# The drain of slot attention into the FFN: slots in two banks, four tiles turned ahead of the router, one low half on VectorE

**Profile.** One profiled execution on the slowest core, in us unless ns is written; L12 is line 12 of the kernel. 1 busy time (PEld: TensorE's weight loads), 2 busy tenths in 40 slices (PEclk: granted clock), 3 DMA queues, 4 the chain that ended last, 5 costly groups with the idle time before them and its releaser, 6 DMA issues.

```text
span 698.7 us, 27782 instructions
## 1 busy us (share of the span) xinstructions
PE 597.3 (85%) x11916; PEld 537.8 (77%) x11916; DVE 598.6 (86%) x1406; ACT 474.2 (68%) x989; POOL 457.8 (66%) x420
## 2 busy tenths in 40 slices
PE   0476799996999799996999699996999899996896
PEld 0366799995788789995788699996688789985575
DVE  4777799998896899998896899998796999997565
ACT  2677567765898367665898367665888377664785
POOL 5343488886676488886677388886677388885121
PEclk9967999999899899999799999999799999999799
DMA  9955200004598800003497800003497300000000
GB/s 183 226 136 174 67 4 4 4 4 103 72 220 159 192 4 5 4 4 103 102 215 135 192 4 3 5 4 91 88 232 144 61 3 5 4 5 2 1 2 14
DMA packets 86854, 52.01 MB, mean 74 GB/s; under 512 B 75907, under 2 KB 80659, under 8 KB 86731
## 3 DMA queue, kind: packets, MB, share of 16 engines
q1 hardware_dynamic: 86731, 50.23, 33.9%
HBM read 30.29 MB, written 0.92 MB: 45 GB/s over the span
## 4 chain that ended last, share of the span: by engine, by line
DVE 41%; PE 25%; issue 15%; POOL 8%; ACT 7%; SPq 2%; DMA 2%; DVEq 0%; POOLq 0%; ACTq 0%
DVE score_ps L1311 9%; DVE soft L1306 5%; DVE top L1300 5%; PE score_ps L580 5%; DVE inv_sum L1358 5%; PE score_ps L569 3%; PE upd_ps L569 3%; POOL ctx_raw L1001 3%; DVE rden L1321 3%; PE score_ps L595 3%; DVE ctx_rows L1139 2%; POOL ctx_rstd L993 2%; DVE npre L1337 2%; DVE score_ps L1315 2%; DMA hidden<-in_ctx_dram 2%
## 5 line engine op out<-in xcount | busy, mean ns | idle before, releaser
L1058 POOL TENSOR_TENSOR attn<-soft,attn 125x672 f16<-125x672 f32 x96 | 140.8, 1468 | 43.0 <-ACT attn L868 43.0
L1074 POOL TENSOR_TENSOR soft<-soft,rden 125x672 f32<-125x672 f32 x88 | 115.7, 1314 | 51.0 <-DVE rden L1321 51.0
L503 PE MATMUL score_ps<-qk,ctx_cols 128*128 128x56 f16 x3456 | 107.2, 188 | 12.4 <-DVE rden L1321 6.8
L503 PEld LDWEIGHTS score_ps<-qk,ctx_cols 128*128 128x128 f16 x3456 | 98.5, 96 | 14.1 <-issue 12.4
L580 PEld LDWEIGHTS score_ps<-w_t,hidden 128*112 128x112 f32 x768 | 96.1, 178 | 9.6 <-ACT hidden L948 0.4
L868 ACT CAST attn<-soft 125x672 f16<-125x672 f32 x96 | 71.2, 745 | 43.5 <-POOL soft L1074 41.9
L580 PE MATMUL score_ps<-w_t,hidden 128*112 128x128 f32 x768 | 98.6, 273 | 0.0
L881 ACT ACTIVATE soft<-soft 125x672 f32<-125x672 f32 x96 | 73.1, 761 | 26.1 <-DVE soft L1306 25.7
L1300 DVE TENSOR_REDUCE top<-score_ps 125x12 f32<-125x672 f32 x96 | 79.1, 824 | 6.0 <-PE score_ps L503 6.0
L517 PE MATMUL upd_ps<-attn,ctx_rows 126*128 126x56 f16 x2304 | 77.3, 189 | 7.8 <-DVE h L1353 5.1
L1311 DVE TENSOR_REDUCE score_ps<-soft 125x12 f32<-125x672 f32 x96 | 81.5, 849 | 1.5 <-ACT soft L881 1.2
(11 more groups left out here) (192 smaller groups left out, 1342.7 us busy)
## 6 DMA issues: line engine op xcount, KB each, us to landing
ctx_raw<-in_ctx_dram SPq DMA_DIRECT2D x24, 672.0 KB
soft<-in_L_ffn_w_dram SPq DMA_DIRECT2D x16, 256.0 KB, 3.5
attn<-in_ctx_dram SPq DMA_DIRECT2D x4, 672.0 KB
soft<-in_ctx_dram SPq DMA_DIRECT2D x3, 672.0 KB
ctx_raw<-in_ctx_dram SPq DMA_DIRECT2D x24, 78.0 KB
x_in<-in_x_dram SPq DMA_DIRECT2D x4, 224.0 KB, 4.1
out_dram<-acc SPq DMA_DIRECT2D x4, 224.0 KB, 2.9
hidden<-in_ctx_dram SPq DMA_DIRECT2D x1, 672.0 KB
```

The costliest lines, as they stand in the source:

```text
L503: mm = pe.matmul(score_ps[:, 2 * (s % 2) + c // HALF, o:o + SLOTS], ctx_cols[:, b, cp, c, :], qk[:, g, qp, (b % GROUP) * SLOTS:(b % GROUP ...
L1058: nc.gpsimd.tensor_tensor(attn[0:TP, s % 3, LO], soft[0:TP, s % 4], attn[0:TP, s % 3, HI], ALU.subtract).then_inc(attn_ready, 1)
L1074: nc.gpsimd.tensor_tensor(a, a, rden[0:TP, s % 2].unsqueeze(2).to_broadcast([TP, CHUNKS, SLOTS]), ALU.mult).then_inc(soft_ready, 1)
```

**Old kernel.**

| what | value |
|---|---|
| median of 3 runs (lowest, highest) | 700.67 us (700.54, 700.85) |
| the profiled execution's own time, its span | 700.39 us, 698.7 us |
| busy share PE, PEld, DVE, ACT, POOL | 85%, 77%, 86%, 68%, 66% |
| mean granted TensorE clock over the span | 0.946 |
| PE L569, up products, x192 / x192 | mean 380 ns / 371 ns |
| POOL L1058, attn low half, 125x672, x96 | mean 1468 ns |
| DVE L1306, 125x672 subtraction, x96 | mean 848 ns |
| DVE L1118, sum of squares, 125x1536, x32 | mean 1732 ns |
| ACT L868, attn high half, x96 | mean 745 ns |

**Reference program.**

```python
x = x + xattn(_layernorm(x), ctx_1024, ...)   # 3 iterations of slot attention and a GRU cell
x = x + ffn(_layernorm(x), router_w, w1, w2)
# xattn: per iteration and batch
scores = einsum('bkd,bmd->bkm', q_proj, k_proj) * SCALE
attn = softmax(scores, axis=-2); attn = attn / (sum(attn, -1) + EPS)
updates = einsum('bkm,bmd->bkd', attn, v_proj)
slots = gru_cell(updates, slots, ...)
# ffn: 8 experts, the 2 with the largest softmax probability weigh
probs = softmax(x @ router_w.T); topk_vals, topk_idx = top_k(probs, 2)
out = sum over e of w_e[:, None] * (gelu(x @ w1[e].T) @ w2[e].T)
```

**Modification.** The slots of the last tile are turned into another bank, and turning tiles 0 to 2 only waits for reuse of the first one. All four tiles of FFN inputs are turned ahead of the router's products, and the fourth tile's router product stands behind the first up product. On ScalarE the next body's first squares stand behind the last high half, and the copies of the fourth tile are made in another order. The low half of the last step is made on VectorE, ahead of the reciprocal of the last but one group, and the normalization of tile 0 stands behind the addition of tile 2.

```diff
+        def slots_home(t):
+            return score_ps[0:ROWS, 1, 0:D] if t == RT - 1 else gru_ps[0:ROWS, 1, t * D:(t + 1) * D]
...
             def turn_slots(i, t):
                 wait(pe, h_ready, nth(i, GSTEPS, GSTEPS - NG + t + 1))
-                wait_reuse(pe, x1_ready, i, RT, t)
-                pe.transpose(gru_ps[0:ROWS, 1, t * D:(t + 1) * D], h[:, t, :], ident[:, :]).then_inc(h_turned, 1)
+                if t < RT - 1:
+                    wait_reuse(pe, x1_ready, i, RT, t)
+                pe.transpose(slots_home(t), h[:, t, :], ident[:, :]).then_inc(h_turned, 1)
...
+            def router_logits(t):
+                return pe.matmul(gru_ps[0:ROWS, 0, t * EXPERTS:(t + 1) * EXPERTS],
+                                 ycols[:, t * ROWS:(t + 1) * ROWS], router_t[:, :], start=True, stop=True)
...
-                turn_ffn_input(i, 0)
                 turn_slots(i, 2)
                 turn_slots(i, 3)
-                turn_ffn_input(i, 1)
-                turn_ffn_input(i, 2)
                 for t in range(RT):
-                    if t == 0:
-                        wait(pe, cols_ready, nth(i, LN_PER, 2))
-                    if t == RT - 1:
-                        turn_ffn_input(i, RT - 1)
-                        wait(pe, cols_ready, nth(i, LN_PER, 3))
-                    mm = pe.matmul(gru_ps[0:ROWS, 0, t * EXPERTS:(t + 1) * EXPERTS],
-                                   ycols[:, t * ROWS:(t + 1) * ROWS], router_t[:, :], start=True, stop=True)
-                mm.then_inc(logits_ready, 1)
+                    turn_ffn_input(i, t)
+                wait(pe, cols_ready, nth(i, LN_PER, 2))
+                for t in range(RT - 1):
+                    router_logits(t)
                 wait(pe, y_split, nth(i, 2, 2))
                 for n in range(CH + DOWN_LAG):
                     if n < CH:
                         up(i, n)
+                    if n == 0:
+                        wait(pe, cols_ready, nth(i, LN_PER, 3))
+                        router_logits(RT - 1).then_inc(logits_ready, 1)
... (ScalarE)
-                if more:
-                    square_ctx(i + 1, 0)
                 attn_hi(i, STEPS - 2)
                 attn_hi(i, STEPS - 1)
                 if more:
+                    square_ctx(i + 1, 0)
                     square_ctx(i + 1, 1)
...
-                    nc.scalar.copy(ycols[:, cols], bank).then_inc(cols_ready, 1)
+                    if n == 0:
+                        nc.scalar.copy(ycols[:, cols], bank).then_inc(cols_ready, 1)
                     nc.scalar.copy(ycols16[:, HI, cols], bank).then_inc(y_hi_ready, 1)
+                    if n == 1:
+                        wait(act, y_split, nth(i, 2, 2))
+                        nc.scalar.copy(ycols[:, cols], bank).then_inc(cols_ready, 1)
... (GpSimd)
                 attn_lo(i, STEPS - 2)
-                attn_lo(i, STEPS - 1)
                 rstd_tile(i, 0)
... (VectorE)
+            def last_attn_lo(i, s):
+                wait(dve, attn_hi_ready, nth(i, STEPS, s + 1))
+                wait(dve, attn_ready, nth(i, STEPS, s))
+                nc.vector.tensor_tensor(attn[0:TP, s % 3, LO], soft[0:TP, s % 4], attn[0:TP, s % 3, HI],
+                                        ALU.subtract).then_inc(attn_ready, 1)
...
                 new_slots(i, LAST - 2)
+                last_attn_lo(i, STEPS - 1)
                 divide_update(i, LAST - 1)
                 add_slots(i, 0)
                 if more:
                     sum_squares(i + 1, 0)
                 divide_update(i, LAST)
                 before_candidate(i, LAST - 1)
                 add_slots(i, 1)
                 before_candidate(i, LAST)
                 scale_candidate(i, LAST - 1)
                 new_slots(i, LAST - 1)
-                norm_tile(i, 0)
                 scale_candidate(i, LAST)
                 new_slots(i, LAST)
                 add_slots(i, 2)
+                norm_tile(i, 0)
                 add_slots(i, 3)
...
                     wait(dve, y_hi_ready, nth(i, 2, n + 1))
-                    wait(dve, cols_ready, nth(i, LN_PER, n + 2))
+                    if n == 0:
+                        wait(dve, cols_ready, nth(i, LN_PER, 2))
```

More of the change, by code:

```diff
@@ L1167, in add_slots @@
                     wait(dve, out_stored, nth(i, DMA, DMA))
-                nc.vector.tensor_tensor(acc[:, t, :], gru_ps[0:ROWS, 1, t * D:(t + 1) * D], x_in[:, t, :], ALU.add)\
+                nc.vector.tensor_tensor(acc[:, t, :], slots_home(t), x_in[:, t, :], ALU.add)\
                     .then_inc(x1_ready, 1)
```

**Predicted.** The prediction took a chain through all engines to bound the drains and TensorE the FFN; 3 x 1.4 + 0.3 - 4 x 1.0 = +0.5 gave 701.2 us, range 698.8 to 703.4.

**Outcome.** New time over old: 1.0068, so slower.

The changed kernel takes 706.16 us (median; the kernel before 700.67 us), a ratio of 1.0068 with a 95% interval of 1.0048 to 1.0089: slower by 0.7%. One by one the executions of both kernels spread over some 6 us, so the ratio of runs on the same chips is the number to go by; it need not equal the quotient of the two medians. The profiled execution took 706.36 us and has a span of 704.6 us (before: 700.39 and 698.7).

What follows compares the result with a forecast made beforehand.

Steps and rivals of the forecast that it cites:

- +4.5 for the low half's move: Attention-to-FFN drains: last low half on VectorE delays the last reciprocal, 3 x 1.4 plus 0.3 us in the fourth.
- -4.0 for the router's new order: Four drains between attention and FFN: turning the fourth tile ahead of the router gains about 1.0 us in each.
- VectorE has to wait for GpSimd's preceding half, and the last-but-one reciprocal slips by 1.5: Drain: VectorE waits until about 320.45, then works 0.85 on the low half; the reciprocal at 319.8 comes 1.5 us later.
- The slip goes through the sum of squares of 1.72 us to the last reciprocal, 1.4 in three drains: VectorE: the sum of squares slips too, delaying the reciprocal heading the last gate chain by 1.4 us in three drains.
- the way in which the forecast saw the kernel end faster: The sum of squares' slip is absorbed later in the gate chain, leaving four gains of 1.0 almost alone: 697.5 us.
- 0.3 stays in the fourth drain: Without a sum of squares, 1.76 us idle absorbs nearly all; about 0.3 stays, the second slot turn awaiting the first addition.
- TensorE's old queue was full, so an earlier low half buys it nothing: Drain: TensorE's queue was full anyway, so the low half's earlier end on VectorE brings no gain.
- The turns ahead of the router let the first up product start 1.2 sooner: Router: fourth tile ready while three router products (1.29) run, so up products start near 332.8 instead of 333.98.
- Each sooner start of the up products is worth 1.0 us per drain, since TensorE sets the pace of the FFN: FFN: TensorE's run through the up products counts; gain 0.75 after one router product, about 1.0 with two small terms.
- 0.1 for the slots' bank: Drain: slots turned without waiting for the bank give perhaps 0.1 us, part of the 1.0 per drain.
- 0.15 for an earlier end of the low granted clock: Drain: the low granted clock may end earlier with unbroken work, 0.15 us more of the 1.0 per drain.

**Why the prediction was wrong.**

The forecast was 701.2 us with a range of 698.8 to 703.4, as a sum of +4.5 for the low half's move and -4.0 for the router's new order. The measured 706.16 us lies above the range. The main cause of the slowdown is the last low half of attention on VectorE, ahead of the last-but-one reciprocal and the next body's first sum of squares: with it put back on GpSimd the kernel took 700.12 us (ratio to before 0.9994), and put into the old kernel without the new order of turns and router it gave 705.86 us (1.0091, interval 1.0056 to 1.0126).

- **VectorE has to wait for GpSimd's preceding half, and the last-but-one reciprocal slips by 1.5: right in kind, a little small.** It slipped by 1.79 in the second drain (5.86 against 4.07 us after the last exponential). The half before it on GpSimd took 1.71, not the 1.45 that half of the old pair's 2.90 gives.
- **The slip goes through the sum of squares of 1.72 us to the last reciprocal, 1.4 in three drains: right.** It was 1.57 in the second. With that sum cut to 0.22 us the last reciprocal came 1.01 sooner and the kernel took 703.32 us. Little of it was absorbed behind that, so the way in which the forecast saw the kernel end faster didn't happen. Of the 1.57, the gate chain (the last group's gate products, its gates and its new slots) gave back 0.4: the last slots came 1.18 late (13.54 against 12.36 us after the last exponential). Some 0.24 of that is VectorE's normalization of tile 0, which no longer stands in the chain; with it left there the last slots came at 13.77.
- **0.3 stays in the fourth drain: right in kind, its size depends on the comparison.** The last reciprocal came 0.57 later (8.31 against 7.74), as TensorE's second turn of slots waits for the first tile's addition. At the last mixing addition 0.23 was left between the old kernel and the one with only the low half moved, but 0.69 between the changed kernel with the low half on GpSimd and on VectorE.
- **TensorE's old queue was full, so an earlier low half buys it nothing: right.** In the second drain the last low half ended 0.92 sooner on VectorE (5.94 against 6.86 us after the last exponential), and TensorE's last update ended 0.56 later and not sooner (8.28 against 7.71), behind the turn of slots that waited for the first addition.
- **The turns ahead of the router let the first up product start 1.2 sooner: right.** With the low half on GpSimd it came 1.36 sooner in the second drain.
- **Each sooner start of the up products is worth 1.0 us per drain, since TensorE sets the pace of the FFN: wrong, and this is the step that failed.** With the low half on GpSimd the four bodies, one by one, were 0.0, 0.2, 0.4 and 0.4 us shorter than before, 1.0 in all in place of 4.0, although the first up product came 1.35 to 1.82 sooner in each. The FFN starts with a chain of its own: last router product, shift, exponential, table load of 1.28 us, first gelu. In the first three bodies the first down product, the fifth up product and ScalarE's whole share of the FFN hang on that gelu, and in six traces the body ended 50.85 to 51.15 us after it, whether the first up product had come 2.1 or 3.5 us ahead of it. The change brought the first three router products a little forward but put the last one behind an up product of 1.28 us, and so with the low half on GpSimd the gelu came at 20.42 us after the last exponential in the second drain, against 20.38 before.

  The waits that were read, 3.1 us of ScalarE for its score tile within an FFN of some 50, told nothing of its first gelu, which starts 0.01 us after the end of the table load. Two small terms of this 1.0 had no row behind them, 0.1 for the slots' bank and 0.15 for an earlier end of the low granted clock. The low clock did end sooner with the new order and the low half on GpSimd (20.1 to 21.2 us after the last exponential in four drains, 21.1 to 23.7 before), but that is one trace of each, and the FFN behind the gelu was no shorter but in the second body.

  With the last router product ahead of the up products, the up products came 0.66 later in the fourth drain, and yet the gelu and the end of the body came 0.7 sooner. By the clock of the device that run, 703.69 us, is not told apart from the changed kernel; this point rests on the traces.

Put together: in the old kernel the low half cost 5.0 us, and the new order gave about one in place of four to set against it. In the trace of the whole change even that one was not seen, with +5.1 over the four bodies: +1.4, +1.2, +2.2 and +0.3. The third has 0.7 of a low granted clock in it (below) and 0.35 more ahead of its last-but-one reciprocal, where VectorE's low half began 0.45 after GpSimd's end and not 0.1. Without these two the sum would be 4.1, close to 5.0 less 1.0. The 0.35 came back in the third drain of both other traces that have the low half on VectorE and the new order, and what causes it is left open. These sums come from one trace of each kernel.

**What to carry to other kernels.**

An instruction moved to an engine that idles on average delays all that stands behind it in that engine's order: look for the next instruction of another stage that had ended just in time (here a sum of squares of 1.72 us that ended 0.1 us before the reciprocal of the critical chain). Before an earlier start of the busiest engine is counted as a gain, follow the first item through all the engines of the pipeline; a stage that is bound by one engine in its steady part can start on the chain of another. And what is put behind one large product "only for the small result" may be the head of the longer chain.

**What the runs showed of the hardware.**

- **GpSimd beside VectorE.** GpSimd's low half takes 1.46 to 1.48 us in the steady steps. The one that starts at 320.70 in the changed kernel, while VectorE's division of two tiles in SBUF (320.23 to 321.09) still runs, takes 1.71. In the six traces 21 low halves start with 0.38 to 0.39 of such a division still to run, and all of them take 1.70 to 1.71; 24 start with 0.07 to 0.08 of one to run and take 1.46 to 1.47, no longer than those beside no division. The Trainium skill, "SBUF — State Buffer", section "SBUF: two separate sides", says that a VectorE operation with two SBUF inputs and a GpSimd operation that reads SBUF exclude each other from a shared pair of ports. The trace agrees in kind, with 0.24 us more where 0.39 us of the two overlap. The delay is some 0.15 less than the overlap, and none where the overlap is 0.07, as if GpSimd's instruction were held only from some 0.15 after its start; that last is an estimate from these two cases, and no run here tests it.
- **The table load.** In the changed kernel the exponential runs from 337.73 to 337.96, the table load from 337.97 to 339.25, the gelu from 339.27. The Trainium skill, "ScalarE: Activation LUTs", section "What ACT_TABLE_LOAD costs", gives 1283 ns for the load, and the trace agrees with 1.28 us; it adds a drain of about 1380 ns for every switch to another set. Here the whole switch took 1.31 us from the exponential's end to the gelu's start, and each of the 24 switches from exponential to gelu in the six traces shows the same, so the measurement decides: no such drain is seen here.
- **The clock in the drain.** The later last reciprocal also gives TensorE more idle time ahead of the last gate products, 1.51 us in place of 0.52. In the changed kernel's third drain the last group's gate products fell into a stretch at the lower of the two clock levels, 1.2 GHz; the timeline's row, and the stretch (length, busy time and count of each engine, granted clock, share and rate of DMA):

```profile
488.14 1.62 PE L563 MATMUL score_ps<-upd,wx_t 128*128 128x112 f32 x6 [1.51 <-DVE upd L1375]
```
```profile
476.00:497.00 21.00, 13.94 (x266) 11.89 (x263) 15.98 (x49) 11.12 (x24) 11.87 (x17) 0.78 0.31 86
```

  The same six products took 0.92 us in the second drain, with the same wait of 1.51 us before them, so that wait alone does not decide it. The low stretch began 10.47 us after the last exponential in the third drain, ahead of these products (10.88), and 13.28 in the second, behind them (10.53). Over the six traces the products took 1.62 in three of the nine drains with the wait of 1.51, and in none of the fifteen with 0.52 to 0.55; what decides among the nine is not shown. It explains 0.7 us of the third drain's 2.2.
- **The spread.** Three runs of the kernel before lay between 700.54 and 700.85 us, and 27 later ones between 696.41 and 705.42, with a mean granted clock between 0.940 and 0.959. Of a difference of half a per cent, three runs that agree tell less than they seem to.
